# Second attention: ring of three banks, x normalised on GpSimd, mask as a matrix product

### What does this kernel compute?

```python
x = x + _L0_xattn_ref(_layernorm(x), ctx_768, ..., mask_1x1xSxS2_bk0)
x = x + _L0_ffn_ref(_layernorm(x), ...)
x = x + _L1_xattn_ref(_layernorm(x), ctx_768, mask_BxS2_bf1, Wq, Wk, Wv, Wo)
x = x + _L1_ffn_ref(_layernorm(x), ...)

def _L1_xattn_ref(x, context, context_mask, Wq, Wk, Wv, Wo):
    q, k, v = x @ Wq, context @ Wk, context @ Wv          # split into 16 heads of 32
    scores = jnp.einsum('bhid,bhjd->bhij', q, k) * scale
    scores = jnp.where(context_mask[:, None, None, :], scores, max_neg)
    attn = jax.nn.softmax(scores, axis=-1)
    out = jnp.einsum('bhij,bhjd->bhid', attn, v)
    return out.transpose(0, 2, 1, 3).reshape(B, N, DIM) @ Wo
```

### What does the change do?

In the second attention the fillers share three banks instead of two and stand elsewhere in the list: the keys of the next sequence come at the end of the eighth unit, and the first tile of x behind them, two sequences ahead. PV needs only one bank. The mask is added by TensorE, as a product of a matrix whose first row is one with a mask that is four times as wide. ScalarE then copies the scores to SBUF, and VectorE only takes the maximum. In both attentions GpSimd normalises x where VectorE did.

```diff
-                before_t = {0: ["x0"], 1: ["wo"], 2: ["q0"], 3: ["wo"], 4: ["q2"], 5: ["wo"], 6: ["q3"], 7: ["wo"]}
-                after_t = {0: ["o", "x1"], 1: ["x3"], 2: ["o"], 3: ["q1"], 4: ["o"], 6: ["o"]}
-                after_pv = {0: ["x2"], 1: ["k0"], 2: ["v0"]}
+                before_t = {0: ["x1"], 1: ["wo"], 2: ["q0"], 3: ["wo"], 4: ["q1"], 5: ["wo"], 6: ["q3"], 7: ["wo"]}
+                after_t = {0: ["o", "x2"], 1: ["x3"], 2: ["o"], 3: ["v0"], 4: ["o"], 5: ["q2"], 6: ["o"], 7: ["k0"]}
+                after_pv = {7: ["X0"]}
...
+                        elif name == "X0":
+                            if 0 <= it + 2 < NSEQ:
+                                made.append(("x", it + 2, 0))
...
-            turns = range(-1, NSEQ + 1)
+            turns = range(-1 if L == 0 else -2, NSEQ + 1)
+            RING = 2 if L == 0 else 3
...
-                return 6 + item[p] % 2
+                return 8 - RING + item[p] % RING
...
-                    at_least(pe, f_free, item[p] - 1)
+                    at_least(pe, f_free, item[p] - RING + 1)
...
+                            if L == 1:
+                                pe.matmul(psum[:, bk, 0:4 * NKEY], selrow[:], mask[:, b, :], start=True, stop=False)
...
+                def take_scores(b, u):
+                    g0 = U0 + b * NU + u
+                    act.wait_ge(s_full, g0 + 1)
+                    at_least(act, t_full, g0 - 1)
+                    act.activation(e[:, g0 % 2].rearrange("p (a h) k -> p a h k", a=2),
+                                   psum[:, 0:2, 0:4 * NKEY].rearrange("p a (h k) -> p a h k", h=4),
+                                   ACT.Copy).then_inc(s_free, 1)
...
                         for p in made:
+                            if L == 1 and p[0] == "S":
+                                take_scores(p[1], p[2])
...
-                    if kind == "x" and i < NT - 2:
-                        norm.normalise(dve, b, i + 2)
...
-                        if n in (6, 7) and it + 2 < NSEQ:
-                            norm.normalise(dve, it + 2, n - 6)
+                        if L == 1 and n == 1 and 1 <= it + 2 < NSEQ:
+                            norm.wait_tiles(dve, it + 1)
+                            norm.statistics(dve, it + 2)
 
             def gpsimd(pool):
+                def tile(b, t):
+                    wait_tile_free(pool, b, t)
+                    norm.normalise(pool, b, t)
...
                 for it in range(NSEQ):
                     for n in range(NU):
...
+                        if L == 0 and n in (0, 1) and it + 1 < NSEQ:
+                            tile(it + 1, n + 2)
-                        if n == 3 and it + 2 < NSEQ:
+                        if n == (3 if L == 0 else 2) and it + 2 < NSEQ:
                             norm.rstds(pool, it + 2)
+                        if n in ((6, 7) if L == 0 else (4, 5)) and it + 2 < NSEQ:
+                            tile(it + 2, n - (6 if L == 0 else 4))
+                        if L == 1 and n in (0, 1) and 2 <= it + 1 < NSEQ:
+                            tile(it + 1, n + 2)
...
-            mask = s.cut([NSEQ, NKEY], F32)
+            mask = s.cut([NSEQ, 4 * NKEY], BF16)
```

More of the change, by code:

```diff
@@ L127, in counter @@
             return counters[-1]
-        W_BYTES, WORK_BYTES, TAIL0 = 57344, 95744, 3712
+        W_BYTES, WORK_BYTES, TAIL0 = 57344, 95680, 3712
         x_sb = ctx.enter_context(nc.sbuf_tensor("x_sb", [P, NSEQ * NT, DM], F32))
@@ L141, in program @@
         psum = ctx.enter_context(nc.psum_tensor("psum", [P, 8, 512], F32))
-        id_zero, id_done = sem("id_zero"), sem("id_done")
+        selrow = ctx.enter_context(nc.sbuf_tensor("selrow", [P, P], BF16))
+        id_zero, id_done, sel_zero = sem("id_zero"), sem("id_done"), sem("selrow_zero")
         amax_ctx = consts[:, 0:1]
@@ L176, in gpsimd @@
                 pool.memset(ones[:], 1.0)
+                pool.memset(selrow[:], 0.0).then_inc(sel_zero, 1)
+                pool.wait_ge(sel_zero, 1)
+                pool.memset(selrow[0:1, :], 1.0)
                 pool.memset(neghalf[:], -0.5)
@@ L404, in normalise, with wait_tiles @@
                                   self.rstd[:, t:t + 1], ALU.subtract, ALU.mult).then_inc(self.xn_done, 1)
+            def wait_tiles(self, eng, b):
+                eng.wait_ge(self.xn_done, START + (b + self.seqs + 1) * NT)
+                eng.wait_ge(self.mv_done, START + (b + self.seqs + 1) * NT)
             def wait_normalised(self, eng, b, t):
@@ L501, in bank, with wait_tile_free @@
             def bank(p):
-                return 6 + item[p] % 2
+                return 8 - RING + item[p] % RING
+            def wait_tile_free(eng, b, t):
+                if t >= 2:
+                    eng.wait_ge(f_full, item["x", b, t - 2] + 1)
+                elif b > 0:
+                    eng.wait_ge(f_full, item["x", b - 1, t + 2] + 1)
             def tensor(pe):
                 def room(p):
-                    at_least(pe, f_free, item[p] - 1)
+                    at_least(pe, f_free, item[p] - RING + 1)
                 def turn_x(p, b, t):
@@ L563, in scores @@
                                                  kbd[:, b % 2, ki, g, :, :].rearrange("p h k -> p (h k)"),
-                                                 start=(n == 0), stop=(n == 2))
+                                                 start=(n == 0 and L == 0), stop=(n == 2))
                     last.then_inc(s_full, 1)
@@ L584, in values @@
                         for n, (vi, ei) in enumerate(first3):
-                            last = pe.matmul(psum[:, 4 + h // 4, (h % 4) * OW:(h % 4 + 1) * OW],
+                            to = psum[:, 4 + h // 4, (h % 4) * OW:(h % 4 + 1) * OW] if L == 0 else \
+                                psum[:, 4, h * OW:(h + 1) * OW]
+                            last = pe.matmul(to,
                                              eT[0:NKEY, g0 % 2, ei, h, :], v[0:NKEY, b % 2, vi, hh, :],
@@ L690, in less_maximum @@
                     i = g0 % 2
[L691 to L696, removed]
+                    m = mask[:, u // 2, :] if L == 0 else None
+                    if L == 0:
+                        dve.wait_ge(s_full, g0 + 1)
+                        dve.tensor_tensor(e[:, i].rearrange("p (a h) k -> p a h k", a=2),
+                                          psum[:, 0:2, 0:4 * NKEY].rearrange("p a (h k) -> p a h k", h=4),
+                                          m.unsqueeze(1).unsqueeze(1).to_broadcast([P, 2, 4, NKEY]),
+                                          ALU.add).then_inc(s_free, 1)
                     dve.wait_ge(s_free, g0 + 1)
@@ L709, in divide @@
                     g0 = U0 + b * NU + u
-                    ov = psum[:, 4:6, 0:4 * OW].rearrange("p a (h x) -> p a h x", x=OW)
+                    if L == 0:
+                        ov = psum[:, 4:6, 0:4 * OW].rearrange("p a (h x) -> p a h x", x=OW)
+                    else:
+                        ov = psum[:, 4, 0:8 * OW].rearrange("p (a h x) -> p a h x", a=2, x=OW)
                     rv = rinv[:, g0 % 2].rearrange("p (a h) -> p a h", a=2)
@@ L762, in vector @@
                 norm.statistics(dve, 0)
-                norm.normalise(dve, 0, 0)
-                norm.normalise(dve, 0, 1)
                 for it in turns:
@@ L777, in vector @@
                                 item_lo(p)
-                        if n == 3 and it + 2 < NSEQ:
-                            if L == 0 and it == -1:
+                        if L == 0 and n == 3 and it + 2 < NSEQ:
+                            if it == -1:
                                 dve.wait_ge(x_in, 16 * (NSEQ - 1))
+                            norm.wait_tiles(dve, it + 1)
                             norm.statistics(dve, it + 2)
-                        if n in (6, 7) and it + 2 < NSEQ:
-                            norm.normalise(dve, it + 2, n - 6)
+                        if L == 1 and n == 1 and 1 <= it + 2 < NSEQ:
+                            norm.wait_tiles(dve, it + 1)
+                            norm.statistics(dve, it + 2)
             def gpsimd(pool):
+                def tile(b, t):
+                    wait_tile_free(pool, b, t)
+                    norm.normalise(pool, b, t)
                 norm.rstds(pool, 0)
+                for t in range(NT):
+                    tile(0, t)
                 norm.rstds(pool, 1)
+                for t in range(2 if L == 0 else NT):
+                    if L == 0 or t < 3:
+                        tile(1, t)
+                if L == 1:
+                    tile(1, 3)
                 for it in range(NSEQ):
@@ L1233, in vector @@
                 flat = mask.rearrange("p b k -> p (b k)")
-                dve.tensor_copy(flat, m8).then_inc(steps, 1)
-                dve.wait_ge(steps, 1)
+                for h in range(4):
+                    dve.tensor_copy(mask[:, :, h * NKEY:(h + 1) * NKEY],
+                                    m8.rearrange("p (b k) -> p b k", k=NKEY)).then_inc(steps, 1)
+                dve.wait_ge(steps, 4)
```

(2 more changed lines are left out.)

### What did one profiled run look like?

One profiled execution on the slowest core, in us unless ns is written; L12 is line 12 of the kernel. 1 busy time (PEld: TensorE's weight loads), 2 busy tenths in 40 slices (PEclk: granted clock), 3 DMA queues, 4 the chain that ended last, 5 costly groups with the idle time before them and its releaser, 6 DMA issues. The chain is left out here.

```text
span 2501.7 us, 35649 instructions
## 1 busy us (share of the span) xinstructions
PE 1988.6 (79%) x13832; PEld 1119.9 (45%) x13832; DVE 1680.6 (67%) x2624; ACT 1008.4 (40%) x1514; POOL 583.8 (23%) x520
## 2 busy tenths in 40 slices
PE   2699989989975799999999478888873567777786
PEld 2365655556643344444444255555552223333332
DVE  6566666666556644444443677777766799999997
ACT  2233333333324433323333233433435756666672
POOL 0122122221110011110100011111110355556562
PEclk9999999999996799999999789999997889999997
DMA  7000000000101100000000300000000000000000
GB/s 272 1 1 1 1 1 1 1 1 1 68 1 70 43 0 0 0 0 0 0 0 1 119 1 1 1 1 1 1 1 34 1 1 17 17 17 17 17 17 34
DMA packets 22261, 47.76 MB, mean 19 GB/s; under 512 B 4465, under 2 KB 4593, under 8 KB 20721
## 3 DMA queue, kind: packets, MB, share of 16 engines
q1 hardware_dynamic: 22144, 46.10, 5.0%
HBM read 37.71 MB, written 8.39 MB: 18 GB/s over the span
## 5 line engine op out<-in xcount | busy, mean ns | idle before, releaser
L604 PE MATMUL psum<-w_mem,work_mem 128*128 128x512 f16 x1152 | 285.1, 406 | 64.9 <-DVE work_mem L745 61.0
L792 POOL TENSOR_TENSOR work_mem<-work_mem 128x616 f32<-128x616 f32 x128 | 155.8, 1217 | 759.5 <-DVE work_mem L698 759.5
L666 ACT ACTIVATE work_mem<-psum 77x1024 f16<-77x1024 f32 x128 | 130.6, 1020 | 380.7 <-PE psum L572 380.7
L522 PE MATMUL psum<-work_mem,w_mem 128*128 128x512 f16 x1152 | 263.1, 379 | 9.9 <-DVE work_mem L730 8.2
L1481 PE MATMUL psum<-work_mem,w_mem 128*128 128x512 f16 x1024 | 252.2, 398 | 7.0 <-DVE work_mem L1647 5.7
L1126 PE MATMUL psum<-w_mem,work_mem 128*128 128x512 f16 x1024 | 232.0, 389 | 17.1 <-DVE work_mem L1187 17.1
L1112 PE MATMUL psum<-work_mem,w_mem 128*128 128x512 f16 x1024 | 241.9, 379 | 0.0
L1469 PE MATMUL psum<-w_mem 128*128 128x512 f16 x512 | 139.7, 399 | 110.0 <-DVE w_mem L1617 97.8
L703 DVE TENSOR_TENSOR work_mem<-psum,work_mem 77x1024 f16<-77x1024 f32 x128 | 155.8, 1217 | 86.7 <-ACT work_mem L666 86.2
L604 PEld LDWEIGHTS psum<-w_mem,work_mem 128*128 128x128 f16 x1152 | 115.5, 103 | 215.7 <-DVE work_mem L745 70.1
L1711 POOL TENSOR_TENSOR work_mem<-work_mem 128x512 f32<-128x512 f32 x120 | 165.1, 1401 | 120.0 <-DVE work_mem L1610 120.0
(11 more groups left out here) (231 smaller groups left out, 3620.9 us busy)
## 6 DMA issues: line engine op xcount, KB each, us to landing
x_sb<-in_x SPq DMA_DIRECT2D x8, 1024.0 KB, 14.3
out_x<-x_sb SPq DMA_DIRECT2D x8, 1024.0 KB, 4.3
w_mem<-in_w_fc SPq DMA_DIRECT2D x1, 4096.0 KB, 14.7
work_mem<-in_w_proj SPq DMA_DIRECT2D x1, 4096.0 KB, 12.7
work_mem<-in_w2T SPq DMA_DIRECT2D x4, 1024.0 KB, 10.4
work_mem<-in_L_wkv SPq DMA_DIRECT2D x1, 3072.0 KB, 14.0
w_mem<-in_w1T SPq DMA_DIRECT2D x3, 1024.0 KB, 6.9
work_mem<-in_L_wq SPq DMA_DIRECT2D x1, 2048.0 KB, 7.6
```

The source lines that it names most:

```text
L522: last = pe.matmul(psum[:, bank(p), :], wq[:, wi, k, j * P:(j + 1) * P], xT[:, xi, k, :], start=(n == 0), stop=(n == 3 * KC - 1))
L604: last = pe.matmul(psum[:, bank(p), :], oT[:, t % 2, oi, c, :], wo[:, wi, c, :], start=(n == 0), stop=(n == 3 * OC - 1))
L666: act.activation(eT[0:NKEY, g0 % 2, 0].rearrange("p h n -> p (h n)"), psum[0:NKEY, 2:4, :].rearrange("p a n -> p (a n)"), ACT.Copy).then_i ...
L792: pool.tensor_tensor(e[:, g0 % 2], e[:, g0 % 2], mx[:, g0 % 2].unsqueeze(2).to_broadcast([P, 8, NKEY]), ALU.subtract).then_inc(less, 1)
```

### How fast was the old version?

| | us |
|---|---|
| median of 3 runs | 2506.23 (2500.69 to 2508.79) |
| the profiled execution, its own time | 2503.45 |
| its span in the profile | 2501.7 |
| TensorE busy in the span | 1988.6 (79%) |
| VectorE busy in the span | 1680.6 (67%) |
| ScalarE busy in the span | 1008.4 (40%) |
| GpSimd busy in the span | 583.8 (23%) |
| second attention: first scores to last projection, from the span's start | 1438.7 to 1908.7 |
| busy from 1600 to 1650: TensorE, VectorE, ScalarE, GpSimd | 42.34, 39.64, 21.30, 9.73 |
| granted TensorE clock from 1600 to 1650, and from 1650 to 1700 | 0.97 and 0.90 |

### What happened to the run time?

Slower: a run takes 1.2% more time than it did.

The changed kernel takes 2536.5 us (median of 4 runs, 2531.93 to 2537.91) where the kernel before took 2505.95 us in the same comparison. The ratio is 1.0121, 95% interval 1.0100 to 1.0142.

What follows compares the result with a forecast made beforehand. In the second attention TensorE and VectorE are both near full, but TensorE waits for VectorE in program order; its waits count. Sum: -32 - 22 - 10 + 22 + 16 + 2 = -24 us, so 2482 us, range 2450 to 2513.

Steps and rivals of the forecast that it cites:

- GpSimd's price: Normalising x on GpSimd: no term in the sum; a tile put at about 1.26 us only in the slower case.
- the rival: Second attention: late third tile of x and keys leave waits and clock; 32 us won, 52 added: 2526 us; slower 0.16.
- The late tile of x: x's third tile, normalised by GpSimd only behind its own subtraction for the same unit, late in every sequence: +12 us.
- nothing: First attention, where TensorE rarely waits: normalising x on GpSimd was counted as no cost.
- The keys: Keys made at a sequence's end: 3.6 us before next scores, TensorE work left 1.6; 2 us in eight sequences, +16 us.
- The wait for the turned output: Second attention, output projection waiting for the low half of the turned attention output: 32 of 41.8 us gone.
- The clock: TensorE's clock dips less often: 10 us won.
- The mask products: Second attention: TensorE pays for 128 mask products of 308 columns, +22 us.
- Other waits: TensorE's waits for VectorE at turns of x and exponentials: 22 of 32 us gone, helped by the third bank.

### Why was the prediction wrong?

A gain of 24 us was forecast, to 2482 us; the kernel became 30.5 us slower. The main cause is the normalisation of x on GpSimd. Back on VectorE it makes the changed kernel 35 us faster (2501.35 us); alone on the kernel before it costs about 22 us (2526.39 against 2504.11 us). The second cause is the place of the keys, at the end of the sequence: with keys and values exchanged the changed kernel takes 2514.08 us, and with both of these repairs 2473.67 us, 30 us faster than the kernel before.

- **GpSimd's price.** The failed step: in the sum, moving the normalisation of x to GpSimd cost nothing, and only the rival priced a tile, at 1.26 us, by an addition of two tensors of the same size on GpSimd. The normalisation, one tensor with a subtracted and a multiplied value per row, takes 2.07 us on GpSimd, always (2072 to 2101 ns over 32 tiles), also where VectorE does nothing; VectorE does it in 0.64 us. The Trainium skill, GPSIMD Engine Reference, section 4.1 (Engine selection), has two-input operations about twice as slow as on VectorE and one-input ones at about line rate. The trace agrees with the first (1264 against 692 ns for 128x512) and not with the second: 2073 against 636 ns is 3.3 times. The measurement decides.
- **Where it lands.** The late tile of x was named, but only as the strongest rival, at 12 us; it cost 17.4 us of direct waits in the second attention. That rival, 2526 us, came nearer than the forecast: the late tile and the keys are in it, but not the price of 2.07 us, nor what was lost in the first attention and ahead of the first scores. Ahead of the first scores, where nothing hides the tiles, normalising on VectorE again won 3.0 us; in the first attention it won 9.3 us. For the first attention "nothing" was written because TensorE rarely waits in it, but at its start, too, x is normalised with nothing beside it (its first scores came at 115.7 instead of 113.6 us), and one tile of the second sequence, behind GpSimd's other work, held TensorE for 4.55 us.
- **The keys.** The mechanism was right, the size was not: 16 us were forecast for eight sequences, 25.1 us measured, and exchanging keys and values won 22 us. The wait was put at 3.6 us of copies and subtractions less 1.6 us of work that TensorE has left. In the trace of one sequence's end it was 4.10 less 1.07 us: ScalarE first finishes its exponential (0.36 us), and TensorE has less left to do.
- **The wait for the turned output.** TensorE's largest wait before, 41.8 us, was that of the output projection for the low half of the turned attention output. 32 us of it were to go; 12.2 us went, and after both repairs it stood at 43.8 us. Relieving VectorE does shorten it: with both repairs and the mask on VectorE each projection waits 2.2 us, with the mask on TensorE 1.4 us. Not all of that is relief, since the mask products themselves stand in the gap before the projection: the changed kernel with the mask on VectorE waits 40.1 us there (2545.95 us in all), with the mask left out 36.6 us (2530.1 us), with the products 29.6 us (2536.5 us). But the new list of fillers took away what had stood between the turn of the output and the projection in the first and third unit (128 rows and 8 heads) of a sequence. 26 of 32 projections wait in the changed kernel and all 32 with both repairs, instead of 20. Third bank and new places alone, with neither GpSimd's normalisation nor late keys nor mask products, made the kernel slower (2512.94 us, ratio 1.0038); the mask product with ScalarE's copy alone made it faster (2486.79 us, 0.9936).
- **The clock.** 10 us were to come back; it stayed at 0.93, since the waits only changed places. With both repairs it rose to 0.99 and the same products took 379.5 instead of 404.6 us. The Trainium skill, TensorE: Matmul & The Clock Gate, part 1, has the gate pass half or all of the clock by how busy the array was of late. The trace agrees: 0.50 behind the wait of 3.02 us at the end of a sequence, 1.00 in the busy stretch before it.
- **The mask products.** The products by which TensorE adds the mask were forecast to cost 22 us; busy time grew by 15.0 us. But leaving them out won only 6 us on the changed kernel (2530.1 us), hardly clear of noise, and nothing measurable on the fastest one, with both repairs and the projection moved (2437.03 against 2438.45 us): they lay in time that TensorE would have waited. A cost in busy time was added to the sum as if it were time.
- **Other waits.** Of 32 us for turns of x and exponentials 22 us were to go; all waits that were there besides the projection's shrank from 40.1 to 10.9 us. This step held, and the two new waits, 42.5 us, took it back. Third bank and new places alone left 20.6 us of these waits, the mask product alone 27.2 us.

What the relief of VectorE could have given was held by the order of the list: the projection moved behind the turn of the exponentials wins 42 us on the kernel before (2460.38 against 2502.45 us) and 35 us on the repaired one. The latter, 2438.45 us, ratio 0.9744, is the fastest here that does all the work.

### What carries over to other kernels?

Price an operation that moves to another engine by a row of the same operation on that engine, not by one of the same size. When a product moves in a static order of work, look at both gaps: whether its result has cover before it is needed, and what the gap that it left had been covering. Time of an engine that stands in nobody's wait is no saving, and time of one that would wait anyway is no cost.

### What did the runs show of the hardware?

In these kernels TensorE's waits also cost clock. With both repairs its idle time between the first scores and the last addition to x fell from 79.8 to 60.4 us, and its busy time for the same products fell by another 25.2 us, as the granted clock went from 0.93 to 0.99 (404.64 x 0.93 and 379.47 x 0.99 are both 376 us). None of the waits of the changed kernel in that stretch was longer than 3.5 us. The sum of the waits alone doesn't set the clock: the kernel before with the mask product alone idled only 55.5 us there, at 0.94. What does was not isolated.

GpSimd's normalisation of 128x512, with one tensor as input, takes 2.07 us, longer than its subtraction of two tensors of 128x616 (1.22 us).
